# The order of the ramp in an eight-core wavelet, attention and feed-forward block: the first image's score maxima and the second pair's gates

## The edit

On VectorE the second pair's last three gate products, its logits and its gate values move in between the first image's maxima. ScalarE takes the second pair's exponential and scaling later. TensorE's sum of the second pair's gates moves from before piece 3 to behind piece 10. No operation is added or taken away.

```diff
--- before.py
+++ after.py
@@ -625,12 +625,12 @@
                 high_part(1, 0, ps_s[0])
                 mid_part(1, 0)
                 high_part(1, 1, ps_s[1])
-                gate_exp(1)
                 mid_part(1, 1)
-                gate_scale(1)
                 evac_values(0)
                 max_high(0, 0)
+                gate_exp(1)
                 max_rows(act, 0, 0)
+                gate_scale(1)
                 evac_values(1)
 
             def slot(t):
@@ -812,21 +812,28 @@
                     gate_product(1, n)
                 rest(0, 1, ps_b)
                 early(1, ps_b)
-                gate_product(1, 0)
-                gate_product(1, 1)
-                rest(1, 0, ps_s[0])
-                gate_product(1, 2, last=True)
                 early_piece(0)
                 early_piece(1)
+                rest(1, 0, ps_s[0])
+                early_piece(2)
+                gate_product(1, 0)
+                early_piece(3)
+                early_piece(4)
+                rest(1, 1, ps_s[1])
+                early_piece(5)
+                early_piece(6)
+                gate_product(1, 1)
+                early_piece(7)
+                early_piece(8)
+                gate_product(1, 2, last=True)
+                early_piece(9)
+                max_low(0, 0)
+                early_piece(10)
                 gate_logits(1)
-                early_piece(2)
-                rest(1, 1, ps_s[1])
+                early_piece(11)
+                early_piece(12)
                 gate_values(1)
-                for n in range(3, HC + 2):
-                    early_piece(n)
-                max_low(0, 0)
-                for n in range(HC + 2, H - 2):
-                    early_piece(n)
+                early_piece(13)
                 weight_size()
                 early_piece(H - 2)
                 early_piece(H - 1)
@@ -1172,7 +1179,6 @@
                     early_piece(n)
                 for side in range(2):
                     project(1, 1, side, ps_s[1])
-                gate_sums(1)
                 for n in range(3, 6):
                     early_piece(n)
                 pe.wait_ge(low_ok, 2)
@@ -1182,7 +1188,9 @@
                     early_piece(n)
                 pe.wait_ge(early_act, 2)
                 maxima_rows(0, 0)
-                for n in range(HC + 2, H - 2):
+                early_piece(HC + 2)
+                gate_sums(1)
+                for n in range(HC + 3, H - 2):
                     early_piece(n)
                 pe.wait_ge(low_ok, 4)
                 pe.wait_ge(v_ok, 1)
```

## What the kernel has to compute

```python
def reference(x, ...):                       # x: (32, 256, 256, 1) f32
    h = tok(x)                               # gated Haar wavelet, 3 levels
    h = h + attn(_layernorm(h))              # 16 heads of 16, keys serve as values
    h = h + ffn(_layernorm(h))               # ternary weight, clipped activations
    return h

def tok(x):
    details = []; cur = x[..., 0]
    for _ in range(3):
        cur, h, v, d = _dwt2(cur); details.append((h, v, d))
    rec = cur * sigmoid(cur.reshape(B, -1) @ Wa + ba)
    for (h, v, d), (Wd, bd) in zip(reversed(details), det_params):
        flat = jnp.stack([h, v, d], axis=1).reshape(B, -1)
        w = softmax(flat @ Wd + bd)          # three gates of a level
        rec = _idwt2(rec, h * w[:, 0], v * w[:, 1], d * w[:, 2])
    return rec

def attn(x):
    k = v = heads(x @ Wk); q = heads(x @ Wq)
    a = softmax(einsum('bhqd,bhkd->bhqk', q * scale, k * scale))
    return merge(einsum('bhqk,bhkd->bhqd', a, v)) @ Wo + bo
```

## The kernel as it stood

| | |
|---|---|
| time, median of 3 (lowest to highest) | 162.11 us (162.03 to 162.26) |
| the profiled execution: its own time, its span | 161.39 us, 159.6 us |
| spans of the 8 cores | 158.7 to 159.6 us |
| PE busy | 126.8 us (79%) |
| PEld busy | 88.5 us (55%) |
| DVE busy | 110.6 us (69%) |
| ACT busy | 70.2 us (44%) |
| POOL busy | 37.8 us (24%) |
| ending chain, by engine | PE 48%, DVE 24%, issue 10%, DMA 7% |

### One profiled run, no edit

How to read it: one execution, slowest core, us unless ns; L and a number is a source line. 1 busy time by engine, 2 the same in 40 slices (tenths; PEclk the granted TensorE clock), 3 DMA queues, 4 the chain that set the end, 5 groups by cost and what they waited for, 6 DMA issues and landing times.

```text
span 159.6 us, 2635 instructions; the slowest of 8 cores (158.7 to 159.6 us)
## 1 busy us (share of the span) xinstructions
PE 126.8 (79%) x892; PEld 88.5 (55%) x892; DVE 110.6 (69%) x300; ACT 70.2 (44%) x152; POOL 37.8 (24%) x53
## 2 busy tenths in 40 slices
PE   0001898797598999599999688999989889899891
PEld 0001686684475476366775366565656557567780
DVE  2696996689994464937468658958997433358893
ACT  3000500164363013245768675737676767633170
POOL 6000002234259930220252500000224025011100
PEclk9999999999655555559999999999999999999999
DMA  4989314013747986000345675405100000000007
GB/s 149 280 272 340 116 26 105 0 50 105 203 142 203 234 199 184 0 6 2 101 136 164 167 184 134 118 2 147 52 4 2 0 4 4 0 0 4 2 0 263
DMA packets 13570, 16.39 MB, mean 103 GB/s; under 512 B 2164, under 2 KB 10484, under 8 KB 13428
## 3 DMA queue, kind: packets, MB, share of 16 engines
q1 hardware_dynamic: 12916, 15.93, 35.5%
q10 hardware_dynamic: 640, 0.29, 0.8%
HBM read 10.87 MB, written 4.19 MB: 94 GB/s over the span
## 4 chain that ended last, share of the span: by engine, by line
PE 48%; DVE 24%; issue 10%; DMA 7%; POOL 3%; SPq 2%; ACT 2%; ACTq 0%; DVEq 0%; POOLq 0%
PE ps_m L1095 9%; PE ps_o L1124 8%; PE ps_s L1109 6%; DVE prob L716 6%; PE ps_b L1054 4%; PE ps_m L1081 3%; PE ps_m L1253 3%; DMA img<-x 3%; DVE negm L891 3%; PE ps_a L1063 3%; DMA h<-img 3%; SPq L323 2%; PE ps_a L1039 2%; DMA ks<-parts_scratch 2%; DVE negm L776 2%
## 5 line engine op out<-in xcount | busy, mean ns | idle before, releaser
L643 ACT ACTIVATE prob<-ps_s 128x512 f32<-128x512 f32 x64 | 37.2, 600 | 26.1 <-PE ps_s L1109 25.7
L891 DVE TENSOR_REDUCE negm<-ps_m 128x2 f32<-128x512 f32 x48 | 31.4, 683 | 14.3 <-PE ps_m L1081 14.3
L1109 PE MATMUL ps_s<-qs,ks 98*128 98x256 bf16 x128 | 25.2, 285 | 1.1 <-ACT prob L643 0.9
L1081 PE MATMUL ps_m<-ks,qs 96*128 96x256 bf16 x96 | 19.6, 288 | 1.7 <-DMA ks<-parts_scratch 1.7
L1124 PE MATMUL ps_o<-prob,vaug 128*32 128x256 f32 x256 | 17.1, 385 | 0.0
L1109 PEld LDWEIGHTS ps_s<-qs,ks 98*128 98x128 bf16 x128 | 11.3, 101 | 10.3 <-ACT prob L643 5.2
L1095 PE MATMUL ps_m<-kx,qx 32*128 32x256 f32 x64 | 15.8, 619 | 1.2 <-DVE negm L776 1.2
L474 POOL TENSOR_TENSOR parts<-res,parts 128x512 bf16<-128x512 f32 x8 | 10.0, 1250 | 26.6 <-ACT parts L535 26.6
L776 DVE TENSOR_REDUCE negm<-ps_m 128x2 f32<-128x512 f32 x16 | 10.3, 684 | 8.0 <-PE ps_m L1095 8.0
L1142 PE MATMUL ps_o<-gpart,blk 128*128 128x10 f32 x4 | 1.2, 368 | 17.0 <-DVE gpart L716 17.0
L1146 PE MATMUL ps_s<-w_attn,ident 128*128 128x256 f32 x40 | 11.4, 445 | 2.6 <-DVE gate L746 2.3
(11 more groups left out here) (160 smaller groups left out, 229.1 us busy)
## 6 DMA issues: line engine op xcount, KB each, us to landing
qs<-parts_scratch SPq DMA_DIRECT2D x16, 128.0 KB, 2.8
ks<-parts_scratch SPq DMA_DIRECT2D x16, 128.0 KB, 2.7
parts_scratch<-parts SPq DMA_DIRECT2D x6, 256.0 KB, 3.3
gw<-gate_w SPq DMA_DIRECT2D x1, 1152.0 KB, 9.2
img<-x SPq DMA_DIRECT2D x2, 512.0 KB, 7.8
ks<-parts_scratch SPq DMA_DIRECT2D x16, 64.0 KB, 2.7
qs<-parts_scratch SPq DMA_DIRECT2D x16, 64.0 KB, 2.5
out<-prob SPq DMA_DIRECT2D x4, 256.0 KB, 2.2
```

Of the source, the lines that this page charges most:

```text
L643: act.activation(flat(prob[:, h % 8]), ps_s[h % 2][:], ACT.Exp, scale=SCALE).then_inc(exp_ok, 1)
L891: dve.tensor_reduce(negm[:, i % 2, half, c, 2 * j:2 * j + 2], scores, AX.X, ALU.max, negate=True).then_inc(max_ok, 1)
L1081: last = pe.matmul(ps_m[g % 3][:, j * T:(j + 1) * T], qs[i % 2][0:KS, 2 * pair + j, c * P:(c + 1) * P], ks[i % 2][0:KS, 2 * pair + j], sta ...
L1109: last = pe.matmul(ps_s[h % 2][:, c * T:(c + 1) * T], ks[i % 2][0:KM, h, c * P:(c + 1) * P], qs[i % 2][0:KM, h], start=True, stop=True)
```

## Measured

The edit cost 1.2% of the run time.

The kernel became slower: it took 163.65 to 164.39 us (median 164.10) beside 162.03 to 162.26 us (median 162.09) before, a ratio of 1.012 (95% interval 1.010 to 1.015).

The account below looks back on a forecast made before the run. The prediction took the chain of waits from image 2's parts to the stacks and the end to bound the kernel, with late gates delaying image 2. Its sum was 162.1 + 1.4 = 163.5 us, range 161.4 to 165.6.

Parts of the forecast that it names:

- TensorE's 3.11 us wait for the second pair's gate products: In the first image's ramp: the change removes this wait, so pieces 3 to 5 can start about 3 us earlier.
- the first image's ramp ends 4 to 7 us earlier: TensorE's early pieces for image 0: they should end 4 to 7 us earlier, little of it usable by the first slot.
- A slack of 4.3 us: Before VectorE takes up image 2: copies landed at about 59.6 us, taken up at 63.87 us, some 4.3 us spare.
- 0.6 us for copies that no longer queue: At image 2's copies: about 0.6 us more slack, because they no longer queue behind other issues.
- The gates at 51.5 us with the full clock: Second pair's gates on VectorE: 51.5 us at full TensorE clock, 54 to 55 us if it falls; 6 to 9 later.
- Image 2 is 1 to 4 us later: After the first slot's three heads: TensorE stands still for image 2, 1 to 4 us later; most of that arrives.
- 1.4 us in the sum: Whole kernel: the net loss, 1.4 us, added to the 162.1 us before.
- No earlier rise of the clock after a longer idle time: TensorE's clock: the lower clock lasts until 72 us, and longer idling brings no earlier rise.
- The strongest other way: First slot: 2.4 GHz kept, image 2's projections take half as long, 2 us won, 160.8 us; any faster result 0.26.

## Afterwards

### Why the prediction was right

The main cause of the measured loss of about 2 us is that the second pair's gates come too late. With the change they come 7.57 us later (median of the cores' traces, 46.00 to 53.57 us), and before it image 2 could have come only 5.4 us later without holding anything up; that is the slack. Image 2's transposes start 2.15 us later (67.28 to 69.43 us), GpSimd's last split of it into bf16 parts is 2.23 us later, and the spans end 2.15 us later. The kernel took 164.10 us against 162.09 us.

Three kernels beside one before that took 161.1 to 162.5 us show this. With nothing changed but the second pair's gate values and their scaling made late, it took 164.6 to 165.2 us, with the gates 8.58 and the transposes 3.06 us later. The changed kernel without GpSimd's last level of the second pair's reconstruction, a chain 5 us shorter behind gates that come as late, took 158.4 to 159.5 us. The changed kernel with its gates only 2.64 us later than before, inside the slack, took 159.7 to 160.1 us.

Point by point:

- TensorE's 3.11 us wait for the second pair's gate products goes, and the first image's ramp ends 4 to 7 us earlier: right, near the lower end. The wait is gone and the first slot starts 4.78 us earlier (62.28 to 57.50 us). None of this reaches the end, because after three heads TensorE waits 8.81 us for image 2 instead of 1.83 us. The gain was real and was turned wholly into a longer wait.
- A slack of 4.3 us, plus 0.6 us for copies that no longer queue, 4.9 us in all: it was 5.4 us. On the slowest cores the 0.6 us is as measured (from the last gate value to the first copy 9.82 us before and 9.22 us after), but the median over the cores shrank only from 9.46 to 9.22 us. The term that was too small is the 4.3 us. The forecast let the second copy land 2.9 us after the end of its issue, at 59.6 us; the trace of the kernel after counts 2.89 us from the start of that issue, 63.51 us, to VectorE's statistics at 66.43 us, which is 0.7 us less. This slack is not listed as a wait, because it lay in VectorE's order: VectorE took image 2 up 1.96 us after the first slot began on every core of the kernel before, though the image had lain there for some 5 us.
- The gates at 51.5 us with the full clock, at 54 to 55 us if the clock falls, and so 6 to 9 us later than before: they came 7.57 us later, at 52.5 to 54.5 us over the cores. The clock fell during the first image's score pieces, at 45.0 to 48.8 us over the cores where it had fallen at 41.2 to 44.1 us, so both halves of the forecast applied in turn.
- Image 2 is 1 to 4 us later and most of that arrives, 1.4 us in the sum: it was 2.15 us later, and all of it arrived. The 1.4 us was 0.6 us too small by the measured times. It had no working of its own; the middle of 1 to 4 us is 2.5 us, so it let little more than half arrive. That share is the term that was mis-sized: no part of the delay was given back, since from GpSimd's last split of image 2 to the end the medians of all six kernels measured are 78.9 to 79.1 us. The slack was under-sized as well, by 0.5 us; alone that would have made the forecast delay too long, so the two errors pull opposite ways.
- No earlier rise of the clock after a longer idle time: right. It rose at 71.4 to 73.5 us over the cores before and at 72.7 to 75.8 us after. It changed little: the stretch from image 2's transposes to its last split took 13.07 us before and 13.15 us after.
- The strongest other way, that TensorE keeps 2.4 GHz into the first slot and the kernel ends at 160.8 us, did not happen. The clock was at 1.2 GHz from 49 us on at the latest, well before the first slot at 57.50 us. Ten unread matmuls put into the wait brought it up for a time; that shortened the same stretch to 12.37 us, and the kernel took 162.4 to 163.4 us, still slower than the one before beside it. So the mechanism exists, worth 0.5 to 0.8 us as far as this run brought the clock up. What a clock held at 2.4 GHz through the first slot would give is not shown.

The Trainium skill, "TensorE: Matmul & The Clock Gate", section "What's actually happening", says that the throttled state is the default and that activity releases it. The trace with the added matmuls agrees: the granted clock goes from 0.50 to 1.00 under them. The kernel before shows activity without a release: TensorE was busy for 8 us at a granted clock of 0.50, as the last section shows.

### What to carry to other kernels

Before work is moved ahead of a long chain, take the chain's slack from the trace: from its landing to its first consumer, and look whether that consumer starts by its place in the program or by a wait. Here image 2 was taken up at the later of two times, the first slot's start + 1.96 us and the gates + 12.8 us. A change that brings the first forward helps only until the second is the later one. The removal of one wait is worth nothing if it makes the next wait end later. The fastest full kernel tried took a part of both: three maxima stood ahead of the gate products and six ahead of the gate values, where the change put thirteen ahead of the values, and it took 159.7 to 160.1 us.

### What the runs showed of the hardware

- TensorE can be busy without a pause and stay at the lower clock. In the kernel before it was busy all the time from 56 to 64 us by the profile, about half of it with f32 pieces that use 32 of the 128 rows, the rest with bf16 transposes and scores and short f32 steps, and the clock stayed at 1.2 GHz:

```profile
56.00:60.00 4.00, 4.00 (x20) 2.89 (x20) 2.36 (x4) 0.57 (x2) 1.25 (x2) 0.50 0.87 207
60.00:64.00 4.00, 4.00 (x18) 2.51 (x19) 2.00 (x5) 1.28 (x3) 0.00 (x0) 0.50 0.62 172
```

  In the kernel with the ten unread f32 matmuls, over all 128 rows and 5.57 us in all, the clock rose while they ran. Which difference between the two stretches matters was not tried.
- When a gate product of VectorE and a split of GpSimd overlap, the one that starts second takes longer. Kernel before, slowest core:

```profile
37.54 0.94 DVE L716 CUSTOM_DVE_ANT_0 prob<-coef,gw 128x768 f32<-128x768 f32 x1
37.64 1.86 POOL L474 TENSOR_TENSOR parts<-res,parts 128x512 bf16<-128x512 f32 x1 [2.39 <-ACT parts L535]
...
38.42 1.89 DVE L716 CUSTOM_DVE_ANT_0 prob<-coef,gw 128x768 f32<-128x768 f32 x1
...
41.66 1.15 POOL L474 TENSOR_TENSOR parts<-res,parts 128x512 bf16<-128x512 f32 x1 [2.17 <-ACT parts L535]
```

  The first product starts ahead of the split and keeps its 0.94 us; the split, 1.15 us at 41.66 us, becomes 0.71 us longer, and 0.84 us of the product were left when it started. The second product starts in that split and becomes 0.95 us longer, with 1.08 us of the split left; the third, at 40.84 us, meets no split until 41.66 us and takes 0.94 us. In the kernel after a product kept 0.95 us, the split begun within it took 1.74 us, and a product begun within another split took 1.59 us. The Trainium skill, "GPSIMD Engine Reference", section "Specifications", says that GpSimd's way to SBUF is shared with VectorE and that they contend when a VectorE instruction has two SBUF inputs, as the products do. The traces agree in the times and can't show the port.
- Distances between milestones repeat far better than the milestones themselves, which differ by up to 2 us between cores of one execution. From VectorE's first statistics of image 2 to TensorE's transposes all cores of five kernels take 3.03 to 3.06 us, with the gates late or on time, and those of the kernel with the added matmuls 2.96 to 2.97 us. Where the clock changes within the stretch this does not hold: from the transposes to GpSimd's last split of image 2 the cores take 12.2 to 13.7 us.
